# Masking the selected cross-attention weights: one VectorE instruction, or a ScalarE and a GpSimd one

## The chip, the core and the metric

The kernel runs on one core of a Trainium2 chip. The metric is the device time of one execution in microseconds (us); the median of three runs stands for a kernel. A profiled execution has its own time, which is a little longer. TensorE, VectorE, ScalarE and GpSimd are written PE, DVE, ACT and POOL in the profile; SP is SyncE, which issues most DMAs; PEld is TensorE's weight load.

## The reference

One decoder layer over 4 batches of 512 tokens with 128 features: a self-attention, a cross-attention that keeps only the 32 largest of 77 scores of a query and head, and a mixture of 8 experts of which each token takes 2. Each block ends in a residual sum and a layer norm. The part that the change touches:

```python
scores = jnp.einsum('bhsd,bhnd->bhsn', Q, K) / SCALE          # 16 heads, 77 keys
topk_scores, topk_indices = jax.lax.top_k(scores, 32)
sparse_weights = jax.nn.softmax(topk_scores, axis=-1)
sel_V = jnp.take_along_axis(V[:, :, None, :, :], topk_indices[..., None], axis=3)
context = jnp.einsum('bhsk,bhskd->bhsd', sparse_weights, sel_V)
```

Gathering is not needed for that: exp of all 77 scores, with every score that is not among the 32 multiplied by 0, times all of V, divided by the sum, is the same.

## The kernel before

The 2048 tokens are cut into 8 units of 256; two units make a batch. The work of one unit goes through all its blocks while other units are in other blocks. The program is a list of steps (name, unit, number) in an order written by hand. Every engine walks through the whole list and runs its own part of each step, so the list fixes the order on each engine, and semaphores fix the rest. `ring_places` gives the five score banks of PSUM out in the same order.

The list is a chain of stretches, two for each unit. `schedule_self(par, ...)` holds the self-attention of one unit: 32 steps `max`, 32 steps `exp` 27 positions later, 8 steps `value`. `schedule_rest(par, ...)` stands between two of them and holds experts (one step at each place, for an earlier unit) and the end of a unit's self-attention (`tail_...`). Everything else is hung in beside them at places listed in tables. `prologue()` writes units 0 to 3 out, `body(b)` is a hardware loop of two turns with `schedule_rest(1)`, `schedule_self(0)`, `schedule_rest(0)`, `schedule_self(1)`, and `epilogue()` has tables of its own. I call the stretch of `schedule_rest(1)` stage B (it holds most of the selection of a unit with an even number) and that of `schedule_rest(0)` stage A (that of an odd unit).

The selection of a unit: `tail_scores` writes 32 tiles of 128 queries x 77 scores to `Sc`. For each group of 8 tiles (four groups, g = 0 to 3), `first_max` (DVE, L1159) finds the top 8, POOL subtracts the largest into `Ec` (L1034), ACT takes exp in place (L907). Steps `select` 4g to 4g+3 are the four rounds on DVE: eight `match_replace` (L1174) overwrite the 8 scores found last with `TAKEN`, eight `max` (L1179) find the next 8. In the last round one `scalar_tensor_tensor` (L1186) takes the place of the `max`: `Ec = (Sc == TAKEN) * Ec` over the 8 tiles, 616 elements in each partition. `select_turn` g on PE (L753) waits for it (semaphore `masked`), turns the weights, ACT copies them out of PSUM to `WcT` (L818, out `W_mem`), and `select_value` on PE (L762) multiplies them with V.

Steps that stand near it in stage B, with their places: 0 `expert_w1`, `tail_flip`, `select` 6 and 7; 1 `expert_w3`; 2 `expert_w1`, `select` 8; 3 `expert_w3`, `tail_back`, `select_turn` 0; 4 `expert_w1`, `prep_turn`, `select_value` 0; 5 `expert_down`, `tail_project`, `select` 9; 7 `prep_project`; 8 `select` 10; 9 `tail_norm`; 10 `select` 11; 11 `expert_down`, `select_turn` 1; 12 `expert_w3`, `tail_stats`, `select_value` 1; 15 `tail_norm2`; 18 `tail_turn`; 20 `tail_query`. In stage A: 3 `select` 7; 4 `expert_w1`; 5 `tail_project`; 7 `select_turn` 1; 13 `select` 10 and 11; 14 to 16 experts; then `tail_norm2` at position 1 and `tail_turn` at position 3 of the next stretch.

- `expert_w1` and `expert_w3`: two matmuls (L797) into one bank; ACT takes silu (L938) or copies (L818, out `xe_mem`); POOL multiplies the two (L1051, out `hh`); `expert_down` (L803) reads it two pairs later.
- `tail_flip`, `tail_back`, `tail_project`: L713, L719, L726 on PE, with an ACT copy `OnT` (L818) between the last two; DVE then adds the residual (L1143) and takes moments; POOL does the root (L976); DVE `tail_norm` (`hn`, L1090), POOL gamma, beta and residual (L1006 to L1008), DVE moments, POOL root, DVE `tail_norm2` (`x`, L1090); PE `tail_turn` (L731), `tail_query` (L735); the query parts go to HBM and come back (SP), then `tail_scores` (L745).
- `prep_turn` and `prep_project`, in stage B only: POOL adds the position table for the next batch (L983), PE turns it (L652), PE projects keys, queries, values (L660, L663); ACT and POOL split them into three bf16 parts (L994, L997); SP saves these and loads them in another layout, which the first `max` of the next stretch (L673) waits for.

Of the kernel before, what the change touches and what calls it, by code (L numbers as in the profile page):

```python
# [55 lines left out]
TAKEN = -3.0e38  # L56
G = 4
# [92 lines left out]
VALUE_FRONT = ((7, 15), (2,))  # L150
JOIN = ((6, 8, 10, 12, 15, 21, 27, 32, 39), (16, 19, 20, 21, 25, 29, 30, 33, 39))
# [21 lines left out]

def schedule_self(par, x=None, tail=None, first=None, select=None, join=None, ffn=None, lag=LAG,
                  start=False):

    before = 1 - par
    beside = merge(
        spread(experts(ffn, NEXP - len(EXPERT_FRONT[before]), NEXP), EXPERT_FRONT[before]),
        spread(named(tail, *TAIL[len(TAIL_MIDDLE[before]):]), TAIL_FRONT[before]),  # L180
        spread(numbered(select, "select", 4 * G - len(SELECT_FRONT[before]), 4 * G), SELECT_FRONT[before]),
        spread(numbered(select, "select_turn", G - len(VALUE_FRONT[before]), G), VALUE_FRONT[before]),
        spread(numbered(select, "select_value", G - len(VALUE_FRONT[before]), G), later(VALUE_FRONT[before])),
        spread(named(join, *JOINS), START_JOIN if start else JOIN[par]),
        spread(named(first, "first_value") + numbered(first, "first_max", 0, G), FIRST[par]),
        spread(numbered(first, "select", 0, len(SELECT_LATE[par])), SELECT_LATE[par]))
    steps = []
    for pos in range(MT + lag + VALUE_LAG + 1):
        if x is not None:
            if pos < MT:  # L190
                steps.append(("max", x, pos))
                if pos % HT == HT - 1:
                    steps.append(("split_max", x, pos // HT))
            turned = pos - TURN_LAG
            if 0 <= turned < MT and turned % HT == HT - 1:
                steps.append(("turn_max", x, turned // HT))
            if lag <= pos < MT + lag:
                steps.append(("exp", x, pos - lag))
            done = pos - lag - VALUE_LAG
            if 0 <= done < MT and done % 4 == 3:  # L200
                steps.append(("value", x, done // 4))
        steps += beside.get(pos, [])
    return steps


def schedule_rest(par, tail=None, select=None, ffn=None, prep=None):
# [5 lines left out]
        spread(numbered(select, "select", len(SELECT_LATE[par]), 4 * G - len(SELECT_FRONT[par])), SELECT_MIDDLE[par]),  # L212
# [26 lines left out]
def ramp():  # L239

    first, second = at(0), at(1)
    beside = merge(self_places(first, RAMP[0]), self_places(second, RAMP[1]), spread(named(first, *TAIL), RAMP_TAIL),
                   spread(named(first, "first_value") + numbered(first, "first_max", 0, G), RAMP_FIRST),
                   spread(numbered(first, "select", 0, len(SELECT_LATE[1])), RAMP_SELECT))
    return [step for place in sorted(beside) for step in beside[place]]
# [12 lines left out]
def body(b, back=0):  # L258
# [16 lines left out]
END_VALUE = ((2, 7, 16, 25), (46, 58, 70, 80))  # L275
# [4 lines left out]
    (82, 85, 88, 91, 94, 97, 100, 100, 101),  # L280
# [4 lines left out]
def epilogue():  # L285
# [5 lines left out]
        spread(numbered(left, "select", start, 4 * G), END_SELECT[0]),  # L291
# [4 lines left out]
        spread(numbered(last, "select", 0, 4 * G), END_SELECT[1]),  # L296
# [4 lines left out]


# [42 lines left out]
def decoder_program(nc, d):  # L345
# [6 lines left out]
    with ctx:  # L352
# [92 lines left out]
        def query_memory(x):  # L445
# [15 lines left out]
            first_done less_max exp_first vcu_done masked weights_turned weights_done cvalue_done  # L461
# [146 lines left out]
        def _(te):  # L608
# [17 lines left out]
            def walk(steps, before):  # L626
# [13 lines left out]
                for name, x, i, place in in_turn(steps, before):  # L640
# [107 lines left out]
                    elif name == "select_turn":  # L748
                        te.wait_ge(s["masked"], x.nth(i, G))
# [66 lines left out]
        def _(act):  # L816
# [20 lines left out]
            def walk(steps, before):  # L837
                for name, x, i, place in in_turn(steps, before):
# [112 lines left out]
        def _(pool):  # L951
# [26 lines left out]
            def walk(steps, before):  # L978
                for name, x, i, place in in_turn(steps, before):
# [48 lines left out]
                    elif name == "first_max":  # L1028
                        pool.wait_ge(s["first_done"], x.nth(i, G))
                        if i == 0:  # L1030
# [4 lines left out]
                           ALU.subtract).then_inc(s["less_max"], 1)  # L1035
                    elif name == "join_project":
# [22 lines left out]
        def _(dve):  # L1059
# [33 lines left out]
            def walk(steps, before):  # L1093
# [4 lines left out]
                for name, x, i, place in in_turn(steps, before):  # L1098
# [62 lines left out]
                    elif name == "select":  # L1161
# [6 lines left out]
                        for k in range(8):  # L1168
# [5 lines left out]
                            v.match_replace(tile, top, tile, TAKEN).then_inc(s["select_step"], 1)  # L1174
# [97 lines left out]
```

## Time and profile before

| | |
|---|---|
| median of 3 runs | 940.39 us (939.43 to 941.15) |
| profiled execution | 947.46 us, of which the span from first to last instruction is 945.6 us |
| PE busy | 744.3 us (79% of the span) |
| DVE busy | 690.6 us (73%) |
| ACT busy | 471.5 us (50%) |
| POOL busy | 312.7 us (33%) |

An engine's busy time is an average over stages with different limits. Times in the rows are microseconds from the start of the span; "mean ns" is the mean duration of one instruction; an idle time stands with what ended it behind an arrow. PEclk 1.00 is a granted TensorE clock of 2.4 GHz, 0.50 is 1.2 GHz.

### The profile page before, as it was taken

The numbers are of one execution on the slowest core, as the hardware profiler recorded it, in microseconds if no ns is written. First come the engines' busy times: TensorE is split into PE (matmuls) and PEld (weight loads), VectorE is DVE, ScalarE is ACT, GpSimd is POOL, SyncE is SP. The second block draws the span as 40 slices with busy tenths as digits, with TensorE's granted clock in tenths as the row PEclk, the third lists the DMA queues.
The fourth block names the chain that finished last, engine by engine and source line by source line (L and its number), as shares of the span: only waits on it lengthen the run. The fifth ranks groups of instructions, "written<-read, shape, count | busy, mean of one in ns | idle before, by whom it ended". The sixth has DMA issues, their size and how long they took to land. (4 is left out here: it accounts for less than half of the span.)

```text
span 945.6 us, 16322 instructions
## 1 busy us (share of the span) xinstructions
PE 744.3 (79%) x4590; PEld 512.2 (54%) x4590; DVE 690.6 (73%) x3925; ACT 471.5 (50%) x922; POOL 312.7 (33%) x302
## 2 busy tenths in 40 slices
PE   3469723688898885988899686988898788779797
PEld 1024312434666364755666364755666366568685
DVE  4458199589967997689957978589957995995300
ACT  3035712247345853467346653467345745645542
POOL 6000224012423364231423254241422244433353
PEclk9569956569989999989899989989889999979998
DMA  6920104300010026000010117000010001000000
GB/s 177 312 82 2 41 23 126 80 2 7 1 34 2 8 89 140 2 14 1 1 34 1 32 39 168 1 13 2 1 34 1 8 1 35 1 7 1 6 1 6
DMA packets 23736, 36.36 MB, mean 38 GB/s; under 512 B 2399, under 2 KB 21779, under 8 KB 22035
## 3 DMA queue, kind: packets, MB, share of 16 engines
q1 hardware_dynamic: 22923, 28.98, 12.2%
q10 hardware_dynamic: 720, 6.30, 1.8%
q8 instruction: 39, 0.64, 0.3%
q14 instruction: 54, 0.44, 0.2%
HBM read 25.45 MB, written 9.62 MB: 37 GB/s over the span
## 5 line engine op out<-in xcount | busy, mean ns | idle before, releaser
L1051 POOL TENSOR_TENSOR hh<-xe_mem 128x512 f32<-128x512 f32 x128 | 163.7, 1280 | 310.0 <-ACT xe_mem L818 304.5
L1119 DVE TENSOR_REDUCE nmax<-bank 128x1 f32<-128x512 f32 x256 | 166.3, 685 | 94.3 <-PE bank L673 93.6
L1174 DVE MATCH_REPLACE8 Sc<-top_next,Sc 128x77 f32<-128x77 f32 x768 | 161.5, 229 | 0.0
L818 ACT ACTIVATE xe_mem<-bank 128x512 f32<-128x512 f32 x128 | 76.3, 596 | 154.1 <-PE bank L797 153.9
L797 PE MATMUL bank<-x2T,w_sb 128*128 128x256 f32 x512 | 145.3, 410 | 4.6 <-issue 3.2
L803 PE MATMUL bank<-hh,w_sb 128*128 128x256 f32 x512 | 138.8, 395 | 10.5 <-POOL hh L1051 10.5
L797 PE MATMUL bank<-xeT,w_sb 128*128 128x256 f32 x512 | 138.0, 393 | 0.0
L673 PE MATMUL bank<-KS,QS 96*128 96x512 bf16 x256 | 110.0, 456 | 27.8 <-DMA QS<-parts_q 25.5
L871 ACT ACTIVATE pool_mem<-bank 128x512 f32<-128x512 f32 x192 | 106.9, 639 | 36.7 <-PE bank L689 33.2
L803 PEld LDWEIGHTS bank<-hh,w_sb 128*128 128x128 f32 x512 | 99.2, 199 | 34.9 <-POOL hh L1051 16.6
L797 PEld LDWEIGHTS bank<-x2T,w_sb 128*128 128x128 f32 x512 | 102.7, 205 | 28.4 <-issue 8.2
L1179 DVE MAX8 top_next<-Sc 128x8 f32<-128x77 f32 x768 | 116.7, 229 | 0.0
L938 ACT ACTIVATE xe_mem<-bank 128x512 f32<-128x512 f32 x128 | 76.4, 597 | 77.2 <-PE bank L797 69.1
L689 PE MATMUL bank<-QS,KS 99*128 99x256 bf16 x512 | 90.5, 292 | 25.4 <-DMA QS<-mrow 8.0
L797 PEld LDWEIGHTS bank<-xeT,w_sb 128*128 128x128 f32 x512 | 97.8, 197 | 17.5 <-issue 2.5
L689 PEld LDWEIGHTS bank<-QS,KS 99*128 99x128 bf16 x512 | 42.2, 102 | 76.4 <-ACT pool_mem L871 22.6
L703 PE MATMUL bank<-pool_mem,VE 128*32 128x256 f32 x768 | 74.0, 415 | 8.7 <-ACT W_mem L871 7.1
L976 POOL TENSOR_TENSOR rstd<-veps,neg_half 128x2 f32<-128x2 f32 x32 | 22.3, 696 | 175.1 <-DVE veps L1085 172.9
L1174 DVE MATCH_VALUE_LOAD Sc<-top_next,Sc 128x8 f32 x768 | 66.2, 86 | 0.0
L673 PEld LDWEIGHTS bank<-KS,QS 96*128 96x128 bf16 x256 | 27.2, 109 | 55.2 <-issue 27.1
L1174 DVE MATCH_REPLACE8 Sc<-top_first_sb,Sc 128x77 f32<-128x77 f32 x256 | 53.7, 225 | 0.0
L1034 POOL TENSOR_TENSOR Ec<-Sc,top_first_sb 128x616 f32<-128x616 f32 x32 | 39.0, 1227 | 39.4 <-DVE top_first_sb L1159 38.5
(135 smaller groups left out, 938.3 us busy)
## 6 DMA issues: line engine op xcount, KB each, us to landing
w_sb<-in_w ACTq DMA_DIRECT2D x3, 2048.0 KB, 24.1
parts_k<-kq_p SPq DMA_DIRECT2D x12, 384.0 KB, 2.9
KS<-parts_k SPq DMA_DIRECT2D x12, 384.0 KB
QS<-parts_q SPq DMA_DIRECT2D x12, 384.0 KB
pool_mem<-parts_qc SPq DMA_DIRECT2D x21, 192.0 KB
parts_q<-kq_p SPq DMA_DIRECT2D x12, 128.0 KB, 1.8
parts_qc<-qc_p SPq DMA_DIRECT2D x24, 64.0 KB, 1.6
pool_mem<-in_x SPq DMA_DIRECT2D x4, 256.0 KB, 3.0
```

Of the source, the lines that this page charges most:

```text
L673: mm(bank_in_turn(place, name, x, i)[:, :], QS[0:KR, head(g, j), q0:q0 + P], KS[0:KR, head(g, j), :], start=True, stop=True).then_inc(s["s ...
L689: last = mm(dst[:, k * U:(k + 1) * U], KS[0:KM, head(g, j), kc * P:(kc + 1) * P], QS[0:KM, head(g, j), x.par * U:(x.par + 1) * U], start=T ...
L703: last = mm(psO[32 * j:32 * j + 32, (g // 2) * U:(g // 2 + 1) * U], VE[:, kc, head(g, j), :], ET[(4 * i + j) % NET][:, k * U:(k + 1) * U], ...
L797: last = mm(dst[:, k * U:(k + 1) * U], w[:, e, c:c + P], src, start=True, stop=True)
L803: last = mm(psF[:, 0:U], w2[:, e, 2 * c2 + k, :], hh[:, i % 2, k * U:(k + 1) * U], start=(i == 0 and k == 0), stop=(i == NF - 1 and k == 1))
L818: return nc.scalar.activation(out, in_, ACT.Identity, **more)
L871: nc.scalar.activation(ET[i % NET], ring[place % RING][:, :], ACT.Exp, scale=SCALE).then_inc(s["exped"], 1)
L938: nc.scalar.activation(sg[:, i % 2, :], ring[place % RING][:, :], ACT.Silu).then_inc(s["h1_done"], 1)
L1051: tt(hh[:, i % 2, :], sg[:, i % 2, :], h3s[:, i % 2, :], ALU.mult).then_inc(s["hidden_done"], 1)
L1119: v.tensor_reduce(nmax[:, g, j, t:t + 1], ring[place % RING][:, :], AX.X, ALU.max, negate=True).then_inc(s["maxed"], 1)
L1174: v.match_replace(tile, top, tile, TAKEN).then_inc(s["select_step"], 1)
L1179: v.max(top_next[:, r, k, :], Sc[:, x.par, 8 * g + k, :]).then_inc(s["select_step"], 1)
```

## The change

The mask leaves the last `select` round and becomes a step `mask` of its own, one place later than that round (`MASK_LAG`). ACT writes 1 or 0 over the scores in `Sc`: Relu(Sc / TAKEN) with `TAKEN` now -2^125, which is 1 for a taken score and 0, or a number near 1e-38, for any other. POOL multiplies `Ec` by it and raises `masked`. Group 3 of the last unit keeps the DVE instruction. The DVE semaphore count of a group falls from 56 to 48, since the last eight `match_replace` no longer raise `select_step`. `select_turn` 1 of an odd unit moves from place 7 to 8, its `select_turn` 3 from 15 to 16 with `join_flip` from 16 to 17; in the epilogue the last `select_turn` and `join_flip` move by one.

```diff
-TAKEN = -3.0e38
+TAKEN = -2.0 ** 125
-VALUE_FRONT = ((7, 15), (2,))
-JOIN = ((6, 8, 10, 12, 15, 21, 27, 32, 39), (16, 19, 20, 21, 25, 29, 30, 33, 39))
+VALUE_FRONT = ((7, 16), (2,))
+JOIN = ((6, 8, 10, 12, 15, 21, 27, 32, 39), (17, 19, 20, 21, 25, 29, 30, 33, 39))
-VALUE_MIDDLE = ((3, 7), (3, 11, 20))
+VALUE_MIDDLE = ((3, 8), (3, 11, 20))
+MASK_LAG = 1
+def selections(x, first, last, places):
+    picks = numbered(x, "select", first, last)
+    rows = [(("mask", x, i // 4), place + MASK_LAG) for (_, _, i), place in zip(picks, places) if i % 4 == 3]
+    return merge(spread(picks, places), spread([step for step, _ in rows], [place for _, place in rows]))
...
-        spread(numbered(select, "select", len(SELECT_LATE[par]), 4 * G - len(SELECT_FRONT[par])), SELECT_MIDDLE[par]),
+        selections(select, len(SELECT_LATE[par]), 4 * G - len(SELECT_FRONT[par]), SELECT_MIDDLE[par]),
...
+def masks_here(x, g):
+    return x.is_unit(NU - 1) and g == G - 1
...
-                        te.wait_ge(s["masked"], x.nth(i, G))
+                        if masks_here(x, i):
+                            te.wait_ge(s["masked_last"], 1)
+                        else:
+                            te.wait_ge(s["masked"], x.nth(i, G))
...
+                    elif name == "mask" and not masks_here(x, i):
+                        act.wait_ge(s["picked"], x.nth(i, G))
+                        part = Sc[:, x.par, 8 * i:8 * i + 8, :]
+                        nc.scalar.activation(part, part, ACT.Relu, scale=1.0 / TAKEN).then_inc(s["marked"], 1)
...
+                    elif name == "mask" and not masks_here(x, i):
+                        rows = slice(8 * i, 8 * i + 8)
+                        pool.wait_ge(s["exp_first"], x.nth(i, G))
+                        pool.wait_ge(s["marked"], x.nth(i, G))
+                        tt(Ec[:, rows, :], Ec[:, rows, :], Sc[:, x.par, rows, :], ALU.mult).then_inc(s["masked"], 1)
...
-                            passed = chosen = chosen + 56
-                            dve.wait_ge(s["select_step"], chosen)
-                            dve.wait_ge(s["exp_first"], x.nth(g, G))
-                            rows = slice(8 * g, 8 * g + 8)
-                            v.scalar_tensor_tensor(Ec[:, rows, :].rearrange("p a b -> p (a b)"),
-                                                   Sc[:, x.par, rows, :].rearrange("p a b -> p (a b)"), TAKEN,
-                                                   Ec[:, rows, :].rearrange("p a b -> p (a b)"), ALU.is_equal,
-                                                   ALU.mult).then_inc(s["masked"], 1)
+                            passed = chosen = chosen + 48
+                            last.then_inc(s["picked"], 1)
```

## Rows read from the trace of the kernel before

**Rows 1.** Groups by line: count, then busy us, mean ns of one, idle before.

```profile
L1186 DVE SCALAR_TENSOR_TENSOR Ec<-Sc,Ec 128x616 f32<-128x616 f32 x32 | 32.5, 1015 | 1.3
...
L907 ACT ACTIVATE Ec<-Ec 128x616 f32<-128x616 f32 x32 | 24.9, 780 | 13.2 <-POOL Ec L1034 13.2
...
L1034 POOL TENSOR_TENSOR Ec<-Sc,top_first_sb 128x616 f32<-128x616 f32 x32 | 39.0, 1227 | 39.4 <-DVE top_first_sb L1159 38.5
...
L1051 POOL TENSOR_TENSOR hh<-xe_mem 128x512 f32<-128x512 f32 x128 | 163.7, 1280 | 310.0 <-ACT xe_mem L818 304.5 <-issue 5.3
```

**Rows 2.** Two lines by themselves: ns min/median/max, first and last start.

```profile
L1186 DVE SCALAR_TENSOR_TENSOR Ec<-Sc,Ec x32: 799/802/1816, 132.5 to 861.8; 128x616 f32<-128x616 f32 x32
...
L1090 DVE TENSOR_SCALAR x<-hres,mv,rstd x32: 332/340/1323, 100.9 to 879.3; 128x128 f32<-128x128 f32 x32
```

**Rows 3.** Timeline of stage A, PE.

```profile
446.41 0.61 PE L726 MATMUL bank<-wsq,OnT 128*128 128x128 f32 x4
...
466.26 0.66 PE L731 MATMUL bank<-ident,x 128*128 128x128 f32 x2 [3.16 <-DVE x L1090]
```

**Rows 4.** Windows around stage A's end: busy by engine, PEclk, DMA share, GB/s.

```profile
462.10:465.50 3.40, 1.00 (x5) 0.55 (x3) 3.37 (x25) 0.55 (x1) 1.93 (x2) 1.00 0.00 0
465.50:472.30 6.80, 6.04 (x16) 4.46 (x17) 6.43 (x33) 1.58 (x3) 1.99 (x2) 0.50 0.00 0
472.30:479.10 6.80, 6.56 (x40) 4.99 (x39) 4.75 (x28) 3.24 (x7) 2.57 (x3) 1.00 0.17 43
```

**Rows 5.** Timeline of stage B and after it, PE.

```profile
338.97 0.66 PE L652 MATMUL bank<-ident,pool_mem 128*128 128x128 f32 x4 [1.37 <-POOL pool_mem L983]
...
341.09 0.61 PE L726 MATMUL bank<-wsq,OnT 128*128 128x128 f32 x4
...
351.50 0.64 PE L762 MATMUL bank<-W_mem,VcU 77*32 77x256 f32 x8 [0.27 <-ACT W_mem L818]
...
361.17 0.41 PE L731 MATMUL bank<-ident,x 128*128 128x128 f32 x2 [2.51 <-DVE x L1090]
...
371.76 0.82 PE L673 MATMUL bank<-KS,QS 96*128 96x512 bf16 x3 [2.21 <-DMA QS<-parts_q]
...
378.05 1.15 PE L745 MATMUL bank<-KcS,pool_mem 72*128 x13 [1.96 <-DMA pool_mem<-parts_qc]
```

**Rows 6.** Timeline of stage B, POOL.

```profile
337.65 1.27 POOL L983 TENSOR_TENSOR pool_mem<-pool_mem 128x512 f32<-128x512 f32 x1
...
348.81 2.28 POOL L997 TENSOR_TENSOR kq_p<-pool_mem,kq_p 128x512 bf16<-128x512 f32 x2
```

**Rows 7.** Timeline of stage A, DVE, at the second mask of an odd unit.

```profile
446.56 0.80 DVE L1186 SCALAR_TENSOR_TENSOR Ec<-Sc,Ec 128x616 f32<-128x616 f32 x1
```

**Rows 8.** Timeline of stage A, DVE, at the third mask.

```profile
459.48 1.11 DVE L1186 SCALAR_TENSOR_TENSOR Ec<-Sc,Ec 128x616 f32<-128x616 f32 x1
```

**Rows 9.** Timeline of stage A, ACT, near the third mask.

```profile
457.94 0.60 ACT L818 ACTIVATE xe_mem<-bank 128x512 f32<-128x512 f32 x1 [1.40 <-PE bank L797]
```

**Rows 10.** Timeline of stage B, ACT.

```profile
333.95 0.60 ACT L818 ACTIVATE xe_mem<-bank 128x512 f32<-128x512 f32 x1 [1.68 <-PE bank L797]
...
336.18 0.38 ACT L818 ACTIVATE OnT<-bank 128x256 f32<-128x256 f32 x1
...
350.37 1.07 ACT L818 ACTIVATE W_mem<-bank 77x512 f32<-77x512 f32 x2
```

**Rows 11.** Timeline of stage B, DVE: start, us, instruction, [idle before, its releaser].

```profile
338.74 0.23 DVE L1174 MATCH_REPLACE8 Sc<-top_next,Sc 128x77 f32<-128x77 f32 x1
...
342.77 0.40 DVE L1143 TENSOR_TENSOR hres<-bank,xpb 128x256 f32<-128x256 f32 x1
...
354.12 1.36 DVE L1186 SCALAR_TENSOR_TENSOR Ec<-Sc,Ec 128x616 f32<-128x616 f32 x1
```

**Rows 12.** Timeline of the epilogue, POOL, behind the masks of unit 6.

```profile
767.85 0.69 POOL L976 TENSOR_TENSOR rstd<-veps,neg_half 128x2 f32<-128x2 f32 x1 [6.23 <-DVE veps L1085]
```

**Rows 13.** Timeline of the epilogue, PE, same place.

```profile
774.75 1.13 PE L803 MATMUL bank<-hh,w_sb 128*128 128x256 f32 x4 [2.06 <-POOL hh L1051]
```

More of the change, by code:

```diff
@@ L180, in schedule_self @@
         spread(named(tail, *TAIL[len(TAIL_MIDDLE[before]):]), TAIL_FRONT[before]),
-        spread(numbered(select, "select", 4 * G - len(SELECT_FRONT[before]), 4 * G), SELECT_FRONT[before]),
+        selections(select, 4 * G - len(SELECT_FRONT[before]), 4 * G, SELECT_FRONT[before]),
         spread(numbered(select, "select_turn", G - len(VALUE_FRONT[before]), G), VALUE_FRONT[before]),
@@ L185, in schedule_self @@
         spread(named(first, "first_value") + numbered(first, "first_max", 0, G), FIRST[par]),
-        spread(numbered(first, "select", 0, len(SELECT_LATE[par])), SELECT_LATE[par]))
+        selections(first, 0, len(SELECT_LATE[par]), SELECT_LATE[par]))
     steps = []
-    for pos in range(MT + lag + VALUE_LAG + 1):
+    for pos in range(max(MT + lag + VALUE_LAG, *beside) + 1):
         if x is not None:
@@ L243, in ramp @@
                    spread(named(first, "first_value") + numbered(first, "first_max", 0, G), RAMP_FIRST),
-                   spread(numbered(first, "select", 0, len(SELECT_LATE[1])), RAMP_SELECT))
+                   selections(first, 0, len(SELECT_LATE[1]), RAMP_SELECT))
     return [step for place in sorted(beside) for step in beside[place]]
@@ L274 @@
 )
-END_VALUE = ((2, 7, 16, 25), (46, 58, 70, 80))
+END_VALUE = ((2, 7, 16, 25), (46, 58, 70, 81))
 END_FIRST = (29, 31, 31, 31, 31)
@@ L290, in epilogue @@
         spread(named(last, *TAIL), END_TAIL),
-        spread(numbered(left, "select", start, 4 * G), END_SELECT[0]),
+        selections(left, start, 4 * G, END_SELECT[0]),
         spread(numbered(left, "select_turn", 0, G), END_VALUE[0]),
@@ L295, in epilogue @@
         spread(named(last, "first_value") + numbered(last, "first_max", 0, G), END_FIRST),
-        spread(numbered(last, "select", 0, 4 * G), END_SELECT[1]),
+        selections(last, 0, 4 * G, END_SELECT[1]),
         spread(numbered(last, "select_turn", 0, G), END_VALUE[1]),
@@ L460, in decoder_program @@
             tail_turned x1T_done qc_proj qc_full qc_hi qc_rest qc_mid qc_low qc_saved qc_moved sc_ready sc_done
-            first_done less_max exp_first vcu_done masked weights_turned weights_done cvalue_done
+            first_done less_max exp_first vcu_done picked marked masked masked_last weights_turned weights_done cvalue_done
             oct_copied join_flipped jon_done join_backed jont_done join_projected jresid_done
@@ L1173, in walk @@
                             top = top_next[:, r - 1, k, :] if r else top_first[:, 8 * g + k, :]
-                            v.match_replace(tile, top, tile, TAKEN).then_inc(s["select_step"], 1)
+                            last = v.match_replace(tile, top, tile, TAKEN)
+                            if r < 3:
+                                last.then_inc(s["select_step"], 1)
                         if r < 3:
@@ L1181, in walk @@
                         else:
-                            passed = chosen = chosen + 56
-                            dve.wait_ge(s["select_step"], chosen)
-                            dve.wait_ge(s["exp_first"], x.nth(g, G))
-                            rows = slice(8 * g, 8 * g + 8)
-                            v.scalar_tensor_tensor(Ec[:, rows, :].rearrange("p a b -> p (a b)"),
-                                                   Sc[:, x.par, rows, :].rearrange("p a b -> p (a b)"), TAKEN,
-                                                   Ec[:, rows, :].rearrange("p a b -> p (a b)"), ALU.is_equal,
-                                                   ALU.mult).then_inc(s["masked"], 1)
+                            passed = chosen = chosen + 48
+                            last.then_inc(s["picked"], 1)
+                    elif name == "mask" and masks_here(x, i):
+                        dve.wait_ge(s["picked"], x.nth(i, G))
+                        dve.wait_ge(s["exp_first"], x.nth(i, G))
+                        rows = slice(8 * i, 8 * i + 8)
+                        v.scalar_tensor_tensor(Ec[:, rows, :].rearrange("p a b -> p (a b)"),
+                                               Sc[:, x.par, rows, :].rearrange("p a b -> p (a b)"), TAKEN,
+                                               Ec[:, rows, :].rearrange("p a b -> p (a b)"), ALU.is_equal,
+                                               ALU.mult).then_inc(s["masked_last"], 1)
                     elif name == "join_project":
```

2 lines of the change are left out of this document (1 added, 1 removed).

## The prediction

> **What bounds the kernel now.** I read the groups by line first, then the timelines of DVE, ACT, POOL and PE side by side through the two kinds of stage, then the windows where PE's clock falls. No engine is the bound of the whole span. The reader should see three things. First, the removed instruction: 32 of L1186, 32.5 us of DVE in all, 1015 ns in the mean but 802 in the median and up to 1816 [rows 1, 2]. Second, in stage A the end of the unit's self-attention is what PE waits for: it stands 3.16 us at `tail_turn` (L731) until DVE has written `x` [rows 3], and in the 3.4 us of that stand DVE is busy for 3.37 and PE for 1.00 [rows 4]. There DVE sets the end, and its masks lie on the way. Third, in stage B it is another chain: the first `max` of the next stretch (L673) stands 2.21 us for DMA loads of the keys and queries, and `tail_scores` (L745) 1.96 us for loads that follow in the same queue [rows 5]. Those loads start when POOL has made the last key part (L997, ending at 351.09 [rows 6]), and that goes back to `prep_turn` (L652), which waited 1.37 us for POOL's L983 [rows 5]. There DVE is not the chain; the order on ACT and POOL is.
>
> **What is removed.** 31 masks leave DVE. Each saves its own time, 0.80 us alone [rows 2], more where it met a POOL instruction. What of it counts is decided by what DVE meets next, so I cost it stage by stage.
>
> **What is added.** 31 ACT instructions and 31 POOL products. The nearest rows are exp on the same 616 elements, 780 ns, for ACT, and for POOL the subtraction on 616 elements with a broadcast operand, 1227 ns, and the product of two full operands on 512, 1280 ns, which in proportion to the elements is 1540 on 616 [rows 1]. I take 0.78 and 1.35 us (bounds 1.23 and 1.54; nearer the subtraction, as part of each is fixed). The weights are then ready 2.13 us after the last `match_replace` instead of 0.80, where both engines are free. More than the durations counts that both new steps wait in order: ACT may not pass the mask until DVE has finished the round (`picked`), POOL not until ACT has (`marked`). Behind them stand expert copies, `OnT` and copies of turned weights on ACT, and expert products, roots and L983 on POOL.
>
> **Stage A (three times, odd units).** The second mask: DVE ended its round at 446.56 and ran the mask until 447.36 [rows 7]. Its next step, `tail_project`, needs PE's L726, which ended at 447.02 [rows 3], so of 0.80 us about 0.3 is left. ACT has by then nothing due from PE, so its new wait is covered; without that cover it would cost 0.78. The third mask took 1.11 us [rows 8], and behind it DVE goes on without another wait, so 1.1 us of it pass on. POOL's product lies ahead of an expert product and a root there; the root is wanted only after DVE's next round, some 3 us later. Against that, ACT meets the third mask step before its copy of 457.94 [rows 9] and must wait for DVE's 459.48 less 0.3: the copy goes to about 460.0, two us later, its expert product behind POOL's mask product as well, and PE's `expert_down` perhaps half a us. PE has its 3.16 us of waiting to cover that. So `x` comes 1.1 to 1.4 us earlier and PE's stand shrinks to some 1.5 us.
>
> The clock comes on top. After the stand of 3.16 us PE had 1.2 GHz granted from 465.5 to 472.3 and did 16 instructions in 6.8 us, against 40 in the next 6.8 us at 2.4 GHz [rows 4]. If the shorter stand leaves the clock at 2.4 GHz, PE wins up to half of that stretch, 3.4 us. But DVE was busy for 6.43 of the 6.80 us [rows 4], and PE's `max` steps wait for DVE to empty the banks, so I take 0.8 us beyond the 1.1. Gain 1.9 us (bounds 1.1 and 4.5), three times: -5.7 us.
>
> **Stage B in the loop (twice, even units).** The second mask (g = 1) now stands on ACT at place 1, directly behind the copy that ended at 334.55 [rows 10]. DVE's round ended at 338.97 [rows 11]. It can move up by the 0.80 us of the first mask at most, and by less, since `tail_flip` ahead of it waits for PE; I take 338.4. ACT stands 3.9 us and marks until 339.2. Behind it come a silu and a copy of 0.60 us and then `OnT`, which goes from 336.18 [rows 10] to 340.4: 4.2 us later. POOL multiplies from 339.2 to 340.5, then has an expert product of 1.28 us, then L983, which goes from 337.65 [rows 6] to 341.8. So L652 goes from 338.97 to 343.1 and L726 with it [rows 5]; DVE's `hres`, which came at 342.77 behind DVE's own work [rows 11], now waits for L726 and comes at 345.8, 3.0 us later. POOL's queue from `hres` to L997 was full, so L997 and the loads come 3.0 to 4.1 us later; I take 3.5.
>
> The third mask makes a second wait, at place 11, ahead of the copies of `select_turn` 1. DVE's round ended at 354.1 [rows 11], now 3.0 us later at 357.1; the copies go from 350.37 [rows 10] to 357.9, and `select_value` 1 (L762) from 351.50 [rows 5] to 359.0, 7.5 us later. PE then reaches L731 at 361.17 less its 2.51 us of waiting [rows 5] plus 7.5, at 366.2, 5.0 us later; and L673 at 371.76 less 2.21 [rows 5] plus 5.0, at 374.6. The loads land at 371.76 plus 3.5, at 375.3. So the loads still decide, and the bare price of the waits is 3.5 us.
>
> Here too the clock comes on top. PE stands idle about 5.5 us ahead of L652 and 3.4 us ahead of L762, both longer than the 3.16 us after which it was granted 1.2 GHz for 6.8 us [rows 4]. From L652 to the end of L726 took 2.7 us [rows 5]; at half the rate that is 2.7 us more on the chain to the loads: 6.2 us. If each of the two stands costs the whole stretch, 3.4 us each, PE comes to L673 at 381.4 and is itself the late one: 9.6 us. I take 6.2 (bounds 3.0 and 9.6), since the first stand is long and its work lies on the chain, while the second has the loads as cover. Twice: +12.4 us.
>
> **The ends.** The first stage B, in the prologue, has no experts, and DVE's work is its longest; but its `tail_scores` wait behind the same kind of loads. I give it 0.5 of the 0.80 us of one mask [rows 2], and as much to unit 7, whose first mask alone lies ahead of the gate: -1.0 us (bounds 0 and -1.6). In unit 6 the masks of groups 0 and 1 lie ahead of a root for which POOL stood 6.23 us [rows 12], with an expert product queued behind it for which PE later stood 2.06 us [rows 13]: twice 0.80, -1.7 us with the waits of the semaphores (bounds 0 and -2.1).
>
> One thing more could count against the change: POOL's own traffic. `x` on DVE takes 340 ns alone and up to 1323 [rows 2]. The Trainium skill (GPSIMD Engine Reference, 1. Specifications) says that GpSimd shares its SBUF interfaces with VectorE and contends with instructions that use both ports or two SBUF inputs; the spread of both lines in the rows agrees. By that rule one `x` of each of the five stages priced above might meet a product, at 1323 less 340 ns, and the sum below would be +8.9 instead of +4.0. By the rows the removed masks suffered most from such meetings, 32.5 us instead of 32 x 0.80 [rows 1, 2], 6.9 us that vanish with them, so I add nothing.
>
> **The sum.** -5.7 + 12.4 - 1.0 - 1.7 = +4.0 us, on the profiled execution's 947.46 us: 951.5. The median of the runs is 7.07 us lower; in its terms 944.4 us.
>
> **The rivals.**
>
> - *The clock stays up in stage A.* Mechanism: the stand at L731 gets short enough that PE keeps 2.4 GHz, at 4.5 us a stage. For: the stretch at 1.2 GHz starts at that stand in [rows 4]. Against: DVE's 6.43 us there. -13.5 + 12.4 - 2.7 = -3.8: 936.6 us, faster. It decides from 3.2 us a stage on, which is (12.4 - 2.7) / 3. Chance 0.21.
> - *The waits of stage B cost their bare price.* The clock does not fall on the chain to the loads: 2 x 3.5 - 5.7 - 2.7 = -1.4: 939.0 us, no change that can be told. For: PE's work there is small. Against: two stands longer than the one in [rows 4]. Chance 0.19.
> - *PE becomes the late one in stage B.* Both stands cost a full stretch at 1.2 GHz: 2 x 9.6 - 5.7 - 2.7 = +10.8: 951.2 us. For: the second stand comes on top of the first. Against: each must last as long as in [rows 4]. Chance 0.15.
> - My forecast, slower by about 4 us, has the rest: 0.45.
>
> **How the numbers follow.** A difference under 0.2% (1.9 us) can't be told from no change. Faster 0.21, same 0.19, slower 0.60. The range reaches from the first rival's time to past the third's: 936 to 953 us; the forecast's own range is 942 to 949.
>
> **What would show it.** L1186 is there once. In stage B of the loop, ACT's new line stands idle for 3 to 4 us until DVE's L1174, once ahead of `OnT` and once ahead of `W_mem`; L652 comes about 4 us later after L713 than before, L762 about 7, and L673 still waits for the loads. In stage A the stand at L731 is shorter than 3.16 us, and the clock in the 7 us behind it tells the first rival from the forecast. The prediction is wrong if ACT never waits for DVE at the second mask of an even unit, or if PE's wait for the loads takes the delay up.

## The result

The changed kernel took 956.10 us in the median of its runs (953.72 to 958.56), the kernel before 940.04 beside it: a ratio of 1.0162, 95% interval 1.0136 to 1.0187, or 15.2 us slower (12.8 to 17.6). The forecast was 4 us slower, 936 to 953 us: the sign was right, the size a quarter, and the time lies outside the range.

The two profiled executions differ by less, 953.6 against 945.6 us of span. The one of before took 947.46 us, 7 above its median; the one of after took 955.40, close to its own. So stretches are compared below with a second execution of the same order of work as well (the control, 940.4 us of span).

In what follows a stand is a time in which an engine has its next instruction but waits for another engine or a load.

First the groups by line of the changed kernel (busy us, mean ns, idle before and its releaser). They answer to [rows 1].

```profile
L1061 POOL TENSOR_TENSOR Ec<-Ec,Sc 128x616 f32<-128x616 f32 x31 | 46.2, 1489 | 123.3 <-ACT Sc L928 123.0
...
L769 PE MATMUL bank<-ident,Ec 128*77 128x128 f32 x256 | 36.6, 290 | 11.2 <-POOL Ec L1061 11.2
...
L928 ACT ACTIVATE Sc<-Sc 128x616 f32<-128x616 f32 x31 | 23.1, 745 | 55.3 <-DVE Sc L1200 55.3
...
L1116 DVE TENSOR_SCALAR x<-hres,mv,rstd 128x128 f32<-128x128 f32 x32 | 14.5, 495 | 2.2 <-POOL rstd L997 2.2
...
L1216 DVE SCALAR_TENSOR_TENSOR Ec<-Sc,Ec 128x616 f32<-128x616 f32 x1 | 0.8, 801 | 0.0
```

Two of these groups in the kernel before, PE's turns (L753, now L769) and `x` (L1090, now L1116):

```profile
L753 PE MATMUL bank<-ident,Ec 128*77 128x128 f32 x256 | 36.3, 289 | 0.5 <-DVE Ec L1186 0.5
...
L1090 DVE TENSOR_SCALAR x<-hres,mv,rstd 128x128 f32<-128x128 f32 x32 | 15.3, 519 | 2.2 <-POOL rstd L976 2.2
```

One mask is left on DVE. ACT marks in 745 ns, close to the 780 that were taken, POOL multiplies in 1489 (1350 taken, 1540 the bound). Read the idle columns: ACT stood 55.3 us ahead of its marks, for DVE, and PE 11.2 us ahead of its turns, for POOL's product. Ahead of the turns it had stood 0.5 us in the kernel before.

Now the first stage B of the loop (start, us, instruction, idle before). ACT, with `OnT` of [rows 10] behind the mark:

```profile
339.29 0.72 ACT L928 ACTIVATE Sc<-Sc 128x616 f32<-128x616 f32 x1 [3.83 <-DVE Sc L1200]
...
340.86 0.39 ACT L834 ACTIVATE OnT<-bank 128x256 f32<-128x256 f32 x1
...
361.27 0.72 ACT L928 ACTIVATE Sc<-Sc 128x616 f32<-128x616 f32 x1 [3.60 <-DVE Sc L1200]
```

POOL; L1004 and L1018 are L983 and L997 of [rows 6]:

```profile
340.14 1.49 POOL L1061 TENSOR_TENSOR Ec<-Ec,Sc 128x616 f32<-128x616 f32 x1 [3.27 <-ACT Sc L928]
...
342.81 1.26 POOL L1004 TENSOR_TENSOR pool_mem<-pool_mem 128x512 f32<-128x512 f32 x1
...
356.00 2.27 POOL L1018 TENSOR_TENSOR kq_p<-pool_mem,kq_p 128x512 bf16<-128x512 f32 x2
```

PE; L665, L739, L778, L744, L686, L758 are L652, L726, L762, L731, L673, L745 of [rows 5]:

```profile
344.12 1.12 PE L665 MATMUL bank<-ident,pool_mem 128*128 128x128 f32 x4 [5.62 <-POOL pool_mem L1004]
...
348.05 1.06 PE L739 MATMUL bank<-wsq,OnT 128*128 128x128 f32 x4
...
363.00 0.71 PE L778 MATMUL bank<-W_mem,VcU 77*32 77x256 f32 x8 [3.96 <-ACT W_mem L834]
...
370.50 0.38 PE L744 MATMUL bank<-ident,x 128*128 128x128 f32 x2
...
380.94 0.81 PE L686 MATMUL bank<-KS,QS 96*128 96x512 bf16 x3
...
385.02 0.74 PE L758 MATMUL bank<-KcS,pool_mem 72*128 x16
```

The two stands of ACT are there. L665 comes 5.15 us later than L652 did, L739 7.0 later, and L686 9.2 later, now without a wait for DMA: PE itself is late.

Stage A, in the same unit as [rows 3, 4]: the stand and the windows (us, PE, PEld, DVE, ACT, POOL busy, PEclk, DMA share, GB/s).

```profile
472.59 0.60 PE L744 MATMUL bank<-ident,x 128*128 128x128 f32 x2 [1.81 <-DVE x L1116]
```

```profile
470.78:472.59 1.81, 0.00 (x1) 0.03 (x1) 1.81 (x9) 0.00 (x0) 0.71 (x1) 1.00 0.01 5
472.59:476.08 3.49, 3.49 (x10) 2.59 (x11) 3.49 (x25) 0.98 (x2) 0.73 (x1) 0.51 0.03 5
476.08:482.88 6.80, 6.32 (x37) 4.95 (x38) 6.21 (x32) 3.83 (x8) 3.84 (x4) 1.00 0.10 29
```

The stand fell from 3.16 to 1.81 us, and 1.2 GHz is granted for 3.4 us behind it instead of 6.8. In the first and the third stage A the stand is 1.80 and 1.81 us, and 2.4 GHz is granted all through the 7 us behind it, where the kernel before has 6.8 us at 1.2 GHz in each.

Last, the turns of unit 7 in the epilogue, PE:

```profile
823.58 1.39 PE L769 MATMUL bank<-ident,Ec 128*77 128x128 f32 x8 [2.98 <-POOL Ec L1061]
...
846.24 1.10 PE L769 MATMUL bank<-ident,Ec 128*77 128x128 f32 x8 [1.82 <-POOL Ec L1061]
860.27 1.10 PE L769 MATMUL bank<-ident,Ec 128*77 128x128 f32 x8 [1.81 <-POOL Ec L1061]
871.47 1.04 PE L769 MATMUL bank<-ident,Ec 128*77 128x128 f32 x8
876.27 0.63 PE L726 MATMUL bank<-ident,OT 128*128 128x128 f32 x4 [1.27 <-ACT OT L834]
```

Three turns stand behind the new product, and the flip of the join (L726, L713 before) behind ACT; in the trace of the kernel before none of the four stands. Neither is in the prediction.

The gate of a unit is the step that chooses its experts; PE's part of it is L768, now L784. From the gate of one unit to that of the next, against the control:

| stretch up to the gate of | control, us | after, us | difference |
|---|---|---|---|
| unit 0 | 192.55 | 195.04 | +2.5 |
| unit 1 (a stage A) | 102.49 | 101.72 | -0.8 |
| unit 2 (a stage B) | 97.51 | 104.03 | +6.5 |
| unit 3 (A) | 110.71 | 109.55 | -1.2 |
| unit 4 (B) | 104.45 | 105.31 | +0.9 |
| unit 5 (A) | 110.79 | 107.17 | -3.6 |
| unit 6 | 95.77 | 92.60 | -3.2 |
| unit 7 | 61.50 | 71.48 | +10.0 |
| the end | 64.62 | 66.71 | +2.1 |

A single execution moves by some us in such a stretch with the clock: up to the gate of unit 7 the twelve profiled executions in which that unit was left as before lie between 61.5 and 65.6 us, with 6.8 us at 1.2 GHz in those of 61.5 to 63.1, 10.2 us in those of 63.1 to 64.3, and 13.7 or 17.1 us in the three of 65.6. So the parts were also timed one by one.

### The profile page after: what moved, and what is told of

It is laid out like the page before. It is cut to its first block and busy times, and to the rows that moved or that the text cites. A ratio compares the mean times of both kernels' runs of the same rounds, so it can differ in the third digit from the quotient of the medians.

```text
span 953.6 us, 16363 instructions
## 1 busy us (share of the span) xinstructions
PE 742.7 (78%) x4590; PEld 508.1 (53%) x4590; DVE 671.1 (70%) x3894; ACT 489.2 (51%) x953; POOL 356.0 (37%) x333
## 5 line engine op out<-in xcount | busy, mean ns | idle before, releaser
L813 PE MATMUL bank<-x2T,w_sb 128*128 128x256 f32 x512 | 141.0, 400 | 4.4 <-issue 2.9
L686 PE MATMUL bank<-KS,QS 96*128 96x512 bf16 x256 | 104.4, 433 | 26.6 <-DMA QS<-parts_q 18.7
L813 PEld LDWEIGHTS bank<-x2T,w_sb 128*128 128x128 f32 x512 | 98.8, 199 | 28.8 <-issue 7.7
L1061 POOL TENSOR_TENSOR Ec<-Ec,Sc 128x616 f32<-128x616 f32 x31 | 46.2, 1489 | 123.3 <-ACT Sc L928 123.0
L716 PE MATMUL bank<-pool_mem,VE 128*32 128x256 f32 x768 | 76.6, 430 | 8.7 <-ACT W_mem L887 7.1
L997 POOL TENSOR_TENSOR rstd<-veps,neg_half 128x2 f32<-128x2 f32 x32 | 22.2, 695 | 151.7 <-DVE veps L1111 149.3
L1200 DVE MATCH_VALUE_LOAD Sc<-top_next,Sc 128x8 f32 x768 | 62.1, 81 | 0.0
L686 PEld LDWEIGHTS bank<-KS,QS 96*128 96x128 bf16 x256 | 26.4, 105 | 54.2 <-DVE nmax L1145 24.6
```

Source lines behind the costliest of these rows:

```text
L686: mm(bank_in_turn(place, name, x, i)[:, :], QS[0:KR, head(g, j), q0:q0 + P], KS[0:KR, head(g, j), :], start=True, stop=True).then_inc(s["s ...
L716: last = mm(psO[32 * j:32 * j + 32, (g // 2) * U:(g // 2 + 1) * U], VE[:, kc, head(g, j), :], ET[(4 * i + j) % NET][:, k * U:(k + 1) * U], ...
L813: last = mm(dst[:, k * U:(k + 1) * U], w[:, e, c:c + P], src, start=True, stop=True)
L1200: last = v.match_replace(tile, top, tile, TAKEN)
```

## The experiments

In the kernels below a table `MOVED` says whose masks go to ACT and POOL; the others are done by DVE behind their pick, as before, and the places of a unit that isn't moved are the old ones. "even" is units 2 and 4 and the first mask of unit 6 (9 masks), "odd" units 3 and 5; marks and products are counted per parity of the unit. A figure in us is the ratio less 1, times 940.4, with its 95% interval. Line numbers shift again: L690 or L692 is `prep_turn` (L652 in the kernel before), L711 the first `max` (L673), L769 is now `tail_turn` (L731), L751 the flip of `OT` (L713), L838 and L844 are expert steps (L797, L803), L859 and L984 copies and the silu on ACT (L818, L938), and L953 or L955 is the mark.

**The control.**

```diff
+MOVED = ()
```

> The changed kernel with all 31 masks given back to VectorE, at the places of the kernel before; only the semaphores are still counted per parity of the unit. Every theory: no difference from the kernel before, within 0.2%, so 938.5 to 942 us. If it is slower by more, the counting itself costs, and the other runs are to be read against this one.

Ratio 1.0002 (0.9976 to 1.0029), +0.2 us. The counting costs nothing that shows.

**The parts alone: even units, odd units, unit 7, unit 0, odd units with unit 6.**

```diff
-MOVED = ()
+MOVED = ("even",)
-MOVED = ()
+MOVED = (1, "odd")
-MOVED = ()
+MOVED = (7,)
-MOVED = ()
+MOVED = (0,)
-MOVED = ()
+MOVED = (1, "odd", 6)
```

> Only the masks of the even units in the loop (9 of the 31: units 2 and 4, and the first of unit 6) go to ScalarE and GpSimd. The prediction's theory (waits of stage B delay the keys' loads): +12.4 us. Theory of places (the loss is where a turn on TensorE stands close behind the mask, the ends above all; read from the two traces, 6.2 and 1.2 us between the gates of units 1 to 2 and 3 to 4): about +7. Rival (every moved mask costs the same wherever it stands, 15.7 / 31 = 0.5 us): +4.6.

1.0064 (1.0041 to 1.0086): +6.0 us (3.9 to 8.1). Half of the prediction's term, and the first mask of unit 6, which the prediction counts with that unit, is in it.

> Only the masks of units 1, 3 and 5 (12 of the 31) go to ScalarE and GpSimd. The prediction's theory (VectorE's chain to x gets shorter): -5.7 us. Theory of places (by the two traces 3.3, 1.1 and 3.8 us won in the three stages): about -8. Rival (0.5 us for every moved mask): +6.1.

0.9988 (0.9964 to 1.0011): -1.1 us (-3.4 to +1.0). The prediction's -5.7 is excluded, the rival's +6.1 too. Its trace, PE in the first stage A:

```profile
256.05 0.41 PE L769 MATMUL bank<-ident,x 128*128 128x128 f32 x2 [1.81 <-DVE x L1141]
...
265.12 0.39 PE L711 MATMUL bank<-KS,QS 96*128 96x512 bf16 x1 [1.58 <-DVE nmax L1170]
```

What PE wins at `x`, 1.35 us, it stands again 9 us later, for DVE's maxima of the bank it wants to fill; in the control the stand there was 0.47 us.

> Only three masks of the last unit go to ScalarE and GpSimd, with the turn and the join one place later, as in the changed kernel. The prediction's theory: -0.5 us. Theory of places (by the two traces the turns stand 1.8 us behind the product three times, and 9 us are lost from the gate of unit 6 to the end): +7 to +9. Rival (0.5 us for every moved mask): +1.5.

1.0071 (1.0046 to 1.0096): +6.7 us (4.3 to 9.0), from three masks and the three places that were moved with them. A mask's price depends on where it stands: three cost as much here, with those places, as nine in the loop.

> Only the four masks of unit 0, in the prologue, go to ScalarE and GpSimd. The prediction: -0.5 us. Theory of the waits (its second mask stands at place 1, as in the loop): by what is left of the whole change, 15.2 less 5.3, less 6.7, plus 1.8, plus the 2 of unit 6, +5 to +7 us. By the two traces, from the first x to the gate of unit 0: +4.9.

1.0039 (1.0020 to 1.0059): +3.7 us (1.9 to 5.5); the interval reaches only the lower end of the +5 to +7 of the text. In the prologue, too, the second mask stands ahead of the step that turns the next input; that step in the control, and then here:

```profile
142.06 1.06 PE L690 MATMUL bank<-ident,pool_mem 128*128 128x128 f32 x4
```

```profile
146.54 1.08 PE L690 MATMUL bank<-ident,pool_mem 128*128 128x128 f32 x4 [5.67 <-POOL pool_mem L1029]
```

> The masks of units 1, 3, 5 and three of unit 6 go to ScalarE and GpSimd, all others stay: the parts of the change that won in the traces. By the run of the odd units alone (-1.8 us, interval -3.4 to +1.0) and 1.3 to 3 us by the trace in unit 6: -3 to -5 us. By the prediction's terms: -7.4. Rival (the odd units gain nothing because TensorE's clock gives it back): within 1 us of no change.

0.9959 (0.9935 to 0.9984): -3.9 us (-6.1 to -1.5), so some -2.8 for unit 6 (3 either way). The disjoint parts add up to +6.0 + 3.7 + 6.7 - 3.9 = +12.5 us (about 4 either way), against 15.2 for the whole.

**The waits of stage B.** The same even units with their later masks stepped further from the pick; then with the second alone stepped away; then only the second mask moved, at the change's place.

```diff
-                rows.append((("mask", x, step[2] // 4), place + MASK_LAG))
+                lag = LATER.get((stage_of(x, step[2] // 4), step[2] // 4), MASK_LAG)
+                rows.append((("mask", x, step[2] // 4), place + lag))
...
+LATER = {("even", 1): 5, ("even", 2): 3, ("even", 3): 2}
...
+LATER = {("even", 1): 5}
...
-    return stage_of(x, g) not in MOVED or x.is_unit(NU - 1) and g == G - 1
+    return stage_of(x, g) not in MOVED or g != 1
```

> As the run with the even units alone (+5.3 us there), but their second, third and fourth mask stand 5, 3 and 2 places behind their pick instead of 1: behind the turn of the next input, behind the root, and behind the copies of the third turn. The amount of work and the engines stay. Theory of the waits (ScalarE's stands of 3.6 to 3.8 us at these two masks delay the loads, and TensorE's clock on top): the loss goes, -1 to +1 us against the kernel before. Rival (the work itself costs, 0.6 us for each of 9 masks): +5 again.

0.9996 (0.9978 to 1.0014): -0.4 us (-2.1 to +1.3). The loss is gone with the same work on the same engines. PE stands 1.37 us at the turn of the input again, as in [rows 5]:

```profile
337.71 0.66 PE L692 MATMUL bank<-ident,pool_mem 128*128 128x128 f32 x4 [1.37 <-POOL pool_mem L1031]
```

> As the run with the even units alone (+5.3 to +6.0 us there), but only the second mask is moved (5 places behind its pick instead of 1); the third stays ahead of the copies of the second turn, the fourth ahead of those of the third. With all three late the loss was gone (-0.3). If the first stand, on the way to the keys' loads, is the cost (the prediction's main term): 0 to +1.5 us. If the second stand and TensorE's clock behind it carry it (the prediction's third rival, TensorE late by itself): +3 to +5.

0.9948 (0.9917 to 0.9979): -4.9 us (-7.8 to -2.0), beyond both expectations: with the first stand away the nine masks win. So the first stand carries the loss, and ACT's later ones none that shows. Why stepping the third and fourth mask away as well loses about 4 us again isn't settled. In the two profiled executions the clock is part of it: the stand at `x` is 3.16 or 3.17 us in both, but in the second and third stage A 2.4 GHz is granted behind it here, and 1.2 GHz for 3.4 us with all three stepped away, where units 3 and 5 take 3.9 us longer.

> Of the even units only the second mask of units 2 and 4 goes to ScalarE and GpSimd, 1 place behind its pick as in the change; nothing else is moved. It prices the wait that the prediction put at 6.2 us a unit by itself. By the prediction: +12.4 less the two masks, +11 to +12. By the difference of the runs with the even units, with this mask early (+6.0) and late (-4.9): +10 to +11. Rival (the bare delay of the loads, 3.5 us a unit): +6 to +7.

1.0089 (1.0055 to 1.0123): +8.4 us (5.2 to 11.6), 4.2 a unit (2.6 to 5.8). The bare delay of 3.5 a unit lies in it; the predicted 6.2, or 5.5 to 6 with the masks taken off DVE, only at its upper edge. ACT, then PE, in its first pass:

```profile
336.84 0.72 ACT L953 ACTIVATE Sc<-Sc 128x616 f32<-128x616 f32 x1 [4.45 <-DVE Sc L1225]
...
338.42 0.39 ACT L859 ACTIVATE OnT<-bank 128x256 f32<-128x256 f32 x1
```

```profile
341.62 1.11 PE L690 MATMUL bank<-ident,pool_mem 128*128 128x128 f32 x4 [6.17 <-POOL pool_mem L1029]
...
365.87 0.41 PE L769 MATMUL bank<-ident,x 128*128 128x128 f32 x2 [2.51 <-DVE x L1141]
...
375.18 0.82 PE L711 MATMUL bank<-KS,QS 96*128 96x512 bf16 x3 [0.93 <-DMA QS<-parts_q]
```

With this mask alone DVE still sets L769 and the DMA loads still set L711, the chain that the prediction followed.

**The same cure in unit 0.**

```diff
+LATER = {(0, 1): 5, (0, 2): 3, (0, 3): 2}
```

> As the run with unit 0 alone (+3.7 us there), but its second, third and fourth mask stand 5, 3 and 2 places behind their pick, as in the late version of the even units. Theory of the waits: the loss goes, -1 to +1 us. Rival (the first mask, or the work itself, costs in the prologue): +3 to +4.

1.0001 (0.9980 to 1.0023), +0.1 us. Its loss, too, was where the masks stood.

**Unit 7.** Later turns; then the first mask back on DVE as well.

```diff
-END_VALUE = ((2, 7, 16, 25), (46, 58, 70, 81))
+END_VALUE = ((2, 7, 16, 25), (49, 61, 73, 81))
...
-END_VALUE = ((2, 7, 16, 25), (46, 58, 70, 81))
+END_VALUE = ((2, 7, 16, 25), (46, 61, 73, 81))
-    return stage_of(x, g) not in MOVED or x.is_unit(NU - 1) and g == G - 1
+    return stage_of(x, g) not in MOVED or x.is_unit(NU - 1) and g in (0, G - 1)
```

> As the run with the last unit alone (+6.7 us there), but its first three turns on TensorE (and the values behind them) come 3 places later, so that expert steps stand between the product and its turn. Theory of the stands (TensorE waits 1.8 us for the product twice or three times, with nothing else to do in its order): the loss goes, 0 to +1.5 us. Rival (GpSimd and ScalarE have 10 us more to do in a stretch full of experts): +6 again.

1.0053 (1.0031 to 1.0075): +5.0 us (2.9 to 7.1). The stands of 1.8 us are gone from its trace, most of the loss isn't. One stand has moved: POOL, PE, and the window behind it.

```profile
808.83 1.51 POOL L1086 TENSOR_TENSOR Ec<-Ec,Sc 128x616 f32<-128x616 f32 x1 [2.45 <-ACT Sc L953]
810.31 1.26 POOL L1102 TENSOR_TENSOR hh<-xe_mem 128x512 f32<-128x512 f32 x1
```

```profile
811.62 2.07 PE L844 MATMUL bank<-hh,w_sb 128*128 128x256 f32 x4 [3.37 <-POOL hh L1102]
```

```profile
810.48:827.55 17.07, 13.41 (x48) 10.05 (x49) 16.03 (x111) 8.31 (x18) 3.63 (x3) 0.50 0.03 8
```

> As the run with the last unit's turns 3 places later (+5.0 us there), but the first mask of the unit stays on VectorE with its turn at the old place; only the second and third mask are moved, with late turns. Theory of the expert product (in that run GpSimd had the first mask's product ahead of an expert product, TensorE stood 3.37 us for it, and 1.2 GHz was granted for 17 us): the loss falls to 0 to +2 us. Rival (the place of the last turn and of the join, one later, costs the rest): stays at +4 to +5.

1.0040 (1.0015 to 1.0065): +3.8 us (1.4 to 6.1). Nearer the rival, though the interval reaches into both expectations; the next run decides.

**The places of unit 7 with no mask moved; then the join's alone.**

```diff
-END_VALUE = ((2, 7, 16, 25), (46, 58, 70, 80))
+END_VALUE = ((2, 7, 16, 25), (46, 58, 70, 81))
-    (82, 85, 88, 91, 94, 97, 100, 100, 101),
+    (83, 85, 88, 91, 94, 97, 100, 100, 101),
...
-    (82, 85, 88, 91, 94, 97, 100, 100, 101),
+    (83, 85, 88, 91, 94, 97, 100, 100, 101),
```

> No mask is moved; only the places of the last turn (81 instead of 80), of its value and of the join (83 instead of 82) are those of the changed kernel. Theory of the expert product: 0 to +1 us. Rival of the run above: +4 to +5.

1.0058 (1.0037 to 1.0079): +5.5 us (3.5 to 7.4). The rival is right: the places cost by themselves, and the loss that was left needs no theory of the expert product.

> No mask is moved; only the start of the last unit's join is at 83 instead of 82, its last turn stays at 80. Theory of the copy (the copy of OT falls behind an expert copy that waits for TensorE, 1.27 us of a stand, and the clock of what follows): +4 to +6 us, as with all three places. Rival (the last turn's place is what costs): 0 to +1.5.

1.0040 (1.0016 to 1.0065): +3.8 us (1.5 to 6.1) for one number. ACT and PE with the join at 83, then ACT in the control:

```profile
861.43 0.60 ACT L859 ACTIVATE xe_mem<-bank 128x512 f32<-128x512 f32 x1 [1.90 <-PE bank L838]
861.93 0.59 ACT L859 ACTIVATE OT<-bank 128x512 f32<-128x512 f32 x1
```

```profile
862.66 0.63 PE L751 MATMUL bank<-ident,OT 128*128 128x128 f32 x4 [1.27 <-ACT OT L859]
```

```profile
862.87 0.60 ACT L984 ACTIVATE xe_mem<-bank 128x512 f32<-128x512 f32 x1 [0.22 <-PE bank L838]
863.47 0.60 ACT L859 ACTIVATE OT<-bank 128x512 f32<-128x512 f32 x1
```

At 83 the copy of `OT` comes right behind a copy for which ACT itself waits for PE, so PE stands 1.27 us with its own next step behind the flip, where the control has no stand. Both kernels stand again, 3.45 and 3.46 us, where the output of unit 6 is turned; the windows behind that stand, at 83 and in the control:

```profile
883.11:893.35 10.24, 8.42 (x28) 7.22 (x29) 1.93 (x8) 5.85 (x11) 0.99 (x2) 0.50 0.05 14
```

```profile
886.49:889.91 3.42, 3.19 (x15) 3.19 (x16) 1.56 (x7) 1.37 (x3) 0.69 (x1) 0.50 0.00 0
```

It isn't this pair alone. In all twenty profiled executions of this case the stand there is 3.45 to 3.47 us. In the fourteen with the join at 82, with moved masks or without, 1.2 GHz is granted for 3.4 us behind it, and from the gate of unit 7 to the end they take 64.4 to 64.9 us. In the six with it at 83, the changed kernel among them, it is 10.2 us five times (66.7 to 67.1 us to the end) and 6.8 us once (65.0). So in five of the six, 2.1 to 2.5 us of the place's price lie there.

**The masks of unit 7 with the old places, alone and in the whole change.**

```diff
-END_VALUE = ((2, 7, 16, 25), (46, 58, 70, 81))
+END_VALUE = ((2, 7, 16, 25), (46, 58, 70, 80))
-    (83, 85, 88, 91, 94, 97, 100, 100, 101),
+    (82, 85, 88, 91, 94, 97, 100, 100, 101),
```

> Three masks of unit 7 go to ScalarE and GpSimd as in the run with unit 7 alone (+6.7 us), but the last turn and the join keep the places of the kernel before. If the places were the loss there (+5.5 by themselves): 0 to +2 us. If the stands of TensorE at the turns and at the first expert product carry it, and the places add little once it stands: +5 to +7.

1.0056 (1.0030 to 1.0082): +5.3 us (2.8 to 7.7).

> The whole change, but the last turn, its value and the join of the last unit keep the places of the kernel before (80, 81, 82 instead of 81, 82, 83). Theory of the places (they alone cost 5.5 us with no mask moved): the change's loss falls from 15 to +8 to +11 us. Rival (in the whole change the stands of the turns decide, and the places cost nothing beside them): stays at +13 to +16.

1.0174 (1.0139 to 1.0208): +16.4 us (13.1 to 19.6). So masks alone cost 5.3, places alone 5.5, and both together 6.7: each is enough for the loss, and taking back one of them wins nothing that shows. In the traces they act mostly in different stretches: the masks alone took 69.9 us up to the gate of unit 7 and 64.5 from there to the end, the join's place alone 65.7 and 67.1, the control 61.5 and 64.6. That both work through PE's stands and the clock behind them fits this; why they don't add up in the times isn't shown.

**The odd units with their old places.**

```diff
-VALUE_FRONT = ((7, 16), (2,))
+VALUE_FRONT = ((7, 15), (2,))
-VALUE_MIDDLE = ((3, 8), (3, 11, 20))
+VALUE_MIDDLE = ((3, 7), (3, 11, 20))
```

(`JOIN` begins at 16 again.)

> As the run with units 1, 3 and 5 alone (-1.1 us by its ratio), but the turns of their second and last mask and the start of their join keep the places of the kernel before. Theory of the places (a place later costs in these units as it does in unit 7): -4 to -6 us. Rival (what is won at x is given back at VectorE's maxima, whatever the places): -1 to -2.

1.0004 (0.9980 to 1.0027): +0.4 us. Their places are not what holds the gain back.

**The parts that win, together.**

```diff
+MOVED = (1, "odd", 6, "even")
+LATER = {("even", 1): 5}
```

> The masks of units 1, 3, 5, of unit 6 and of the even units, the second mask of the even units 5 places behind its pick; units 0 and 7 as before. If the parts add up (odd and unit 6: -3.9; even with one mask late: -4.9): -8 to -9 us. If both give VectorE the same relief (the clock of the stages behind): -4 to -6.

0.9912 (0.9879 to 0.9946): -8.3 us (-11.4 to -5.1), 933.69 us in the median. The two gains add up, though the interval doesn't rule out the -6 of the other expectation, and this version beats both kernels. Its masks, 24 on POOL and 8 left on DVE:

```profile
L1088 POOL TENSOR_TENSOR Ec<-Ec,Sc 128x616 f32<-128x616 f32 x24 | 35.8, 1490 | 90.8 <-ACT Sc L955 90.8
...
L955 ACT ACTIVATE Sc<-Sc 128x616 f32<-128x616 f32 x24 | 18.0, 752 | 21.5 <-DVE Sc L1227 21.5
L1245 DVE SCALAR_TENSOR_TENSOR Ec<-Sc,Ec 128x616 f32<-128x616 f32 x8 | 8.7, 1085 | 0.3
```

ACT's idle ahead of the marks is 21.5 us for 24, against 55.3 for 31.

## Why the prediction was wrong

| term | forecast, us | measured, us |
|---|---|---|
| odd units, stage A | -5.7 | -1.1 (-3.4 to +1.0) |
| even units, stage B in the loop | +12.4 | +6.0 (3.9 to 8.1) |
| unit 0 | -0.5 | +3.7 (1.9 to 5.5) |
| unit 7 | -0.5 | +6.7 (4.3 to 9.0) |
| unit 6 | -1.7 | about -2.8 (3 either way), a difference of two runs, without its first mask |
| all | +4.0 | +12.5 by the parts, +15.2 (12.8 to 17.6) as a whole |

- **Unit 7, the step that failed most.** "As much to unit 7, whose first mask alone lies ahead of the gate" weighs what DVE saves and nothing else. The turns on PE stand two places behind the mask there, among expert steps that fill PE, ACT and POOL; and the change moves the last turn and the join by one place, which was costed at nothing with no cover named. By itself each cost some 5 us: 5.3 the masks, 5.5 the places.
- **Unit 0.** "Its `tail_scores` wait behind the same kind of loads" was taken as a reason for a small gain. It was one for the same loss as in the loop: the second mask stands ahead of the same step there, which came 4.5 us later.
- **Stage B.** The mechanism is shown, in its first pass nearly step by step. The stage began 0.9 us later than before (its flip at 333.33 us, against 332.43); less that, L665 came at 343.2 (343.1 forecast), and POOL's last key part ended at 357.4, 6.3 us later than in [rows 6] (6.2 with the clock). From there the third rival holds, against the prediction's sign that the first `max` "still waits for the loads": PE, not the loads, came last to L686, at 380.0 with the 0.9 us taken off (381.4 in the working of that bound). But the term stood for both passes, and the second gave less (+0.9 us in the table, against +6.5). Two things were missing. The rows were all from the first pass. In the second the kernel before has 1.2 GHz behind `prep_turn` already, and the changed one loses nothing more by it; PE, before and then after:

```profile
553.16 0.66 PE L652 MATMUL bank<-ident,pool_mem 128*128 128x128 f32 x4 [1.97 <-POOL pool_mem L983]
...
556.18 1.06 PE L726 MATMUL bank<-wsq,OnT 128*128 128x128 f32 x4
```

```profile
559.96 0.66 PE L665 MATMUL bank<-ident,pool_mem 128*128 128x128 f32 x4 [3.19 <-POOL pool_mem L1004]
...
562.72 1.06 PE L739 MATMUL bank<-wsq,OnT 128*128 128x128 f32 x4
```

From the start of the first line to the end of the second it is 4.1 us and then 3.8 us, against 2.7 and 5.0 in the first pass. Less the later start of the stage, POOL's last key part ends only 2.8 us later there. The other thing: the second mask by itself costs 8.4 (5.2 to 11.6), not 12.4, and the other seven masks of these units win, which the prediction had at nothing. By the difference of two runs it is 2.4 us, which alone isn't clear of the noise; but with the second mask stepped away all nine win 4.9.
- **Stage A.** The stand shrank to 1.81 us (some 1.5 forecast), and 1.2 GHz lasted 3.4 us less. The value was mis-sized: 1.9 us each, at least 1.1, against 0.4 each by the runs (1.1 at the most). "PE's `max` steps wait for DVE" was named as what takes some of it back; it took more than that, 1.58 us at L711 in the first of the stages (0.47 in the control).
- **The clock's rival** (it stays up in stage A, faster) is refuted as a forecast of the time: the odd units alone gained 1.1 us (3.4 at the most), against its 13.5. Its trace had the clock at 2.4 GHz all through the first stage A, and up to the gate of unit 1 that left no more than 0.8 us against the control (101.69 us, against 102.49). In the changed kernel the clock stayed up behind the first and the third stand, and by the table units 1 and 5 took 0.8 and 3.6 us less, not 4.5 each.
- **Contention.** The Trainium skill (GPSIMD Engine Reference, 1. Specifications) has GpSimd and VectorE contend for shared SBUF interfaces, which would have given +8.9 us through `x`. The trace doesn't show it there: `x` took 495 ns in the mean beside 31 products more, 519 before. The Trainium skill (GPSIMD Engine Reference, 4.1 Engine selection) puts elementwise work of two inputs on GpSimd at about twice VectorE's time; POOL's product against DVE's mask, 1489 against 801 ns or 1.86 times, agrees.

That the sign came out right is in part luck: of the 12.5 us that the parts add up to, 10.4 come from the two ends, which the forecast had as a gain of 1.0, while it priced stage B 6.4 us too high and the gain of stage A 4.6 us too high. The range failed because each end was given an interval of its saving alone, with no upper bound for a new wait.

## What to carry to other kernels

Moving work to an idle engine moves it into that engine's order: for each moved step, list what stands behind it there and when its input is really ready, at every place where the step occurs, ends included. Five places instead of one between pick and mark, for one mask of each even unit, turned +6.0 us into -4.9. And steps that are moved by one place for room are a change of their own: with nothing else changed three of them cost 5.5 us here, and the join alone 3.8.

## What the runs showed of the hardware

- An equal stand of some 3.45 us was followed by 1.2 GHz for 3.42 us in the control and for 10.24 us with the join one place later; by place the executions agree, fourteen of fourteen and five of six. A stand of 3.16 us at `x` was followed by 1.2 GHz for 6.8 us (the kernel before), for 3.4 us or not at all (the even units with their second mask stepped away). So the length of a stand alone doesn't tell what follows it; what else decides, the runs don't show.
- In stretches with the same order of work, the time at 1.2 GHz differs from one execution to the next, 6.8 to 17.1 us up to the gate of unit 7, and the stretch with it, 61.5 to 65.6 us: a gain read from one pair of traces is not a gain.
- A POOL product that writes over one of its two full operands takes 1489 ns on 616 elements, and the same with other neighbours (1490 in the last version).
